# Projecting tokens by all nine taps before the sampling products, in a deformable convolution followed by a mixture of experts

### What does this kernel compute?

```python
om = conv(ln_c(x), w_off) + b_off                 # 27 maps: 9 y, 9 x offsets, 9 masks
sampled = bilinear_sample(ln_c(x), ys, xs) * sigmoid(mask)      # [B, C, 9, 16, 16]
x = x + einsum('bckhw,ock->bohw', sampled, w_dcn)
t = tokens(x)                                     # [4, 256, 64]
g = layer_norm(t)
w = softmax over the top 2 of (g @ Wg + bg)
t = t + sum_e w[e] * (gelu(g @ W1[e] + b1[e]) @ W2[e] + b2[e])  # 8 experts, 64 -> 256 -> 64
```

### Which lines change?

The order of the two products is exchanged. The normalized tokens, transposed (`xnt`, a copy of the bank from which `xpad` is filled), are first multiplied by `w_dcn` of all nine taps, 576 columns: `PA` makes five taps, `PB` four, and `ea` and `eb` evict them into `proj`. The `M` steps multiply `proj` by the sampling matrices of all taps and accumulate in one bank, for each half of the source pixels in a half of the partitions. `xr` adds both halves with the factor 0.5 in two dependent instructions. `se` and `C` are gone. The token order of images 2 and 3 is now that of the others. All step lists and bank homes are new; some copies change between ScalarE and VectorE; the warm-up matmuls, nine ahead of the steps and four after `xnT0`, are thirteen ahead. The position rows are loaded ahead of the gate weight and the biases. The row products (`R`) stay in fp32. The stores to the output at the end keep their order: that which waits for `fin0` first, then those for `fin1.0` and `fin1.1`.

```diff
-WARM = 9
+WARM = 13
+SPLIT = 5
...
 PE_ORDER = (
-    "xnT0 early4 conv0 xnT2 xnT3 omT0 xnT1 conv2 conv3 conv1 R2.0 R2.1 R3.1 T0.0 T0.2 T0.3 R3.0 T0.1 T0.4 omT1 T0.5 T0.8 T0.7 "
-    "T0.6 M0.0 M0.4 M0.1 M0.3 M0.2 T1.0 T1.1 T1.3 T1.5 T1.2 T1.4 T1.7 T1.6 T1.8 M1.0 M1.3 M1.2 M1.4 M1.1 C0.0 C1.0 C0.1 C1.1 M2.2 "
-    "oT1 oT0 M2.0 M2.3 M2.1 M2.4 xT0 xT1 C2.0 M3.0 M3.1 C2.1 gate0 H0.2.0 H0.0.0 H0.1.1 H0.1.0 H0.0.1 H0.2.1 oT2 M3.3 M3.2 wdT0 "
-    "M3.4 C3.0 O0.1 C3.1 sp0.0 sp0.1 H0.3.0 oT3 O0.0 O0.2 xT2 xT3 H0.3.1 gate1 H1.0.0 H1.0.1 H1.1.0 H1.1.1 H1.2.1 wdT1 O0.3 O1.0 "
-    "sp1.0 sp1.1 H1.3.1 H1.2.0 H1.3.0 O1.1 O1.2 O1.3.0 F0 O1.3.1 Fa1.0 Fa1.1 F1.0 F1.1 "
+    "xnT0 conv0 xnT1 PA0 xnT2 xnT3 omT0 conv1 conv2 conv3 R2.1 R2.0 R3.0 omT1 T0.1 T0.0 PB2 PB0 PA1 PA2 T0.3 R3.1 T0.4 T0.2 T0.5 "
+    "T0.7 PB1 M0.0 T0.8 T0.6 T1.0 T1.1 M0.4 M0.1 M0.3 M1.0 M0.2 T1.3 T1.2 T1.6 T1.4 T1.5 T1.7 T1.8 M1.1 M1.4 M1.2 M1.3 M2.0 oT0 "
+    "PA3 oT1 PB3 M2.4 M2.3 M2.1 M2.2 xT1 xT0 M3.0 oT2 gate0 H0.2.0 H0.0.0 H0.1.1 H0.0.1 M3.2 M3.1 M3.3 M3.4 H0.1.0 H0.2.1 oT3 "
+    "wdT0 xT2 O0.0 sp0.0 sp0.1 xT3 O0.2 O0.1 H0.3.0 gate1 H0.3.1 H1.0.1 H1.1.0 H1.0.0 O0.3 H1.1.1 H1.2.1 H1.2.0 wdT1 O1.0 sp1.1 "
+    "H1.3.0 H1.3.1 sp1.0 O1.1 O1.2 F0 O1.3.0 O1.3.1 Fa1.0 Fa1.1 F1.0 F1.1 "
 ).split()
 ACT_ORDER = (
-    "xpl0 om0 xpl2 xpl3 xpl1 tanhm0 abs0 om2 selr0 om3 ay2 al2 tm2 tl2 om1 E0.0 tm3 E0.3 ay3 E0.1 E0.2 tanhm1 E0.5 abs1 E0.7 E0.6 "
-    "se0.0 al3 E0.4 se0.3 E1.0 E1.1 tl3 E1.5 E1.2 se0.1 E1.7 E1.4 E1.8 se1.2 se0.4 se1.1 se1.3 se2.2 se2.3 se2.1 xs1 xs0 se2.4 "
-    "g0.2.0.1 tanhd0 se3.1 g0.0.0.0 g0.2.0.0 g0.0.0.1 g0.1.0.0 g0.1.0.1 g0.1.1.0 g0.1.1.1 g0.2.1.0 se3.3 g0.0.1.1 g0.0.1.0 se3.4 "
-    "wts0 g0.2.1.1 ss0.1 g0.3.0.1 g0.3.0.0 xs2 xs3 g0.3.1.1 g0.3.1.0 g1.0.0.1 g1.0.0.0 g1.0.1.1 tanhd1 g1.0.1.0 g1.1.1.0 g1.1.0.1 "
-    "g1.1.0.0 g1.1.1.1 g1.2.1.1 wts1 g1.2.1.0 ss1.0 ss1.1 g1.2.0.0 g1.2.0.1 g1.3.1.0 g1.3.0.0 g1.3.0.1 g1.3.1.1 "
+    "xpl0 xq0 xpu1 om0 xpl1 xpu2 xpl2 xq2 xpu3 xpl3 tanhm0 abs0 xq3 om1 ea0 om3 tl2 al2 ay2 tm2 ay3 E0.1 eb2 E0.0 eb0 abs1 "
+    "tanhm1 ea2 E0.3 E0.4 ea1 al3 tm3 E0.2 E0.7 E0.5 tl3 E0.8 E0.6 E1.0 E1.1 E1.3 E1.2 E1.4 E1.5 E1.8 E1.6 E1.7 ea3 eb3 xs0 "
+    "g0.2.0.1 g0.2.0.0 g0.0.0.0 g0.1.1.0 selr0 g0.1.1.1 tanhd0 g0.0.1.0 g0.0.0.1 g0.0.1.1 g0.1.0.0 g0.1.0.1 g0.2.1.1 g0.2.1.0 "
+    "xs2 ss0.0 g0.3.0.1 g0.3.0.0 g0.3.1.1 g1.0.1.1 tanhd1 g0.3.1.0 g1.1.0.0 g1.1.0.1 g1.0.0.0 g1.0.0.1 g1.0.1.0 g1.1.1.1 "
+    "g1.1.1.0 g1.2.0.0 g1.2.1.1 wts1 g1.2.0.1 g1.2.1.0 ss1.1 g1.3.0.1 ss1.0 g1.3.0.0 g1.3.1.1 g1.3.1.0 "
 ).split()
 DVE_ORDER = (
-    "stats0 stats1 xn0 base0 xpu0 xn2 xn3 xn1 xpu2 xpu3 pos0 dist0 xpu1 relu0 haty0 pr0.1.0 pr0.0.0 pr0.0.1 pr0.1.1 hr2.0 hr2.1 "
-    "hr2.2 pr0.2.0 pr0.2.1 pr0.4.0 pr0.4.1 pr0.3.0 pr0.3.1 pos1 dist1 E0.8 relu1 haty1 pr1.2.1 pr1.0.0 pr1.0.1 pr1.1.0 hr3.0 "
-    "pr1.1.1 pr1.2.0 pr1.3.0 pr1.3.1 pr1.4.1 pr1.4.0 hr3.1 hr3.2 E1.6 E1.3 se0.2 se1.0 pd2.0 pd2.2 se1.4 pd2.1 pd2.3 xr0 xr1 "
-    "pd2.4 st0 st1 se2.0 lna0 lna1 pd3.0 pd3.1 xr2 se3.0 top0 idx0 pd3.2 pd3.3 wd0 st2 pd3.4 se3.2 lna2 xr3 ss0.0 st3 lna3 tmp0.1 "
-    "tmp0.2 tmp0.0 top1 idx1 wd1 tmp0.3 tmp1.0 tmp1.1 tmp1.2 fin0 tmp1.3.0 tmp1.3.1 fin1.0 fin1.1 "
+    "stats0 stats1 xn0 xpu0 xn1 xn2 xn3 base0 xq1 pos0 dist0 om2 relu0 haty0 pr0.0.1 pr0.2.1 pr0.0.0 hr2.0 pr0.1.1 hr2.1 pos1 "
+    "hr2.2 pr0.1.0 dist1 pr0.2.0 pr0.3.0 relu1 pr0.3.1 haty1 hr3.0 pr0.4.0 pr0.4.1 pr1.0.1 hr3.1 pr1.0.0 eb1 pr1.1.1 hr3.2 "
+    "pr1.1.0 pr1.3.0 pd2.0 pr1.2.0 pr1.3.1 pr1.2.1 pr1.4.0 pr1.4.1 pd2.1 pd2.2 xr0 pd2.3 pd2.4 xr1 st0 st1 lna0 lna1 pd3.0 xr2 "
+    "xs1 pd3.1 top0 pd3.2 st2 pd3.3 pd3.4 idx0 wd0 xr3 lna2 st3 wts0 lna3 ss0.1 fold0 tmp0.2 xs3 tmp0.1 tmp0.0 top1 idx1 tmp0.3 "
+    "wd1 tmp1.0 tmp1.1 tmp1.2 tmp1.3.0 tmp1.3.1 fin1.0 fin1.1 fin0 "
 ).split()
 POOL_ORDER = (
-    "rstd0 rows0 rstd1 sel0 dw3 rstdt0 rstdt1 rstdt2 rstdt3 ya0.1 ya0.2 ya0.3 ya1.1 ya1.2 "
+    "rows0 rstd0 rstd1 sel0 dw3 rstdt0 rstdt1 rstdt2 rstdt3 ya0.1 ya0.2 ya0.3 ya1.1 ya1.2 "
 ).split()
 ORDERS = dict(PE=PE_ORDER, ACT=ACT_ORDER, DVE=DVE_ORDER, POOL=POOL_ORDER)
 HOMES = (
...
-        wdcn = sb("wdcn", [P, CHUNKS, O])
+        wproj = sb("wproj", [P, TAPS * O])
...
+        xnt = sb("xnt", [P, NB, HW])
...
-        smp = sb("smp", [P, NB, CHUNKS, HW])
+        proj = sb("proj", [P, NB, ST, TAPS * O])
...
-                    shape = [W, RPT, len(chunk_taps(q)) * HW]
+                    shape = [RPT, W, len(chunk_taps(q)) * HW]
                     there = hats_spread[b, q]
-                    sp.dma_start(spread_hats[:, i, 0, taps, :], flat[1].unsqueeze(1).broadcast_to(shape)).then_inc(there, 16)
+                    sp.dma_start(spread_hats[:, i, 0, taps, :], flat[1].unsqueeze(0).broadcast_to(shape)).then_inc(there, 16)
                     for s in range(ST):
-                        down = flat[0, s * RPT:(s + 1) * RPT].unsqueeze(0).broadcast_to(shape)
+                        down = flat[0, s * RPT:(s + 1) * RPT].unsqueeze(1).broadcast_to(shape)
...
+                elif kind == "xq":
+                    act.wait_ge(*saved(xpad_low, f"xpl{b}"))
+                    act.wait_ge(*saved(xpad_high, f"xpu{b}"))
+                    act.activation(xnt[:, b, :], bank(f"xnT{b}")[:, 0:HW], ACT.Copy).then_inc(xnt_saved["ACT"], 1)
+                elif kind == "ea":
+                    act.wait_ge(proj_low, upto(f"PA{b}"))
+                    act.activation(proj[:, b, :, 0:SPLIT * O], two_halves(f"PA{b}", SPLIT), ACT.Copy).then_inc(low_saved["ACT"], 1)
+                elif kind == "eb":
+                    act.wait_ge(proj_high, upto(f"PB{b}"))
+                    act.activation(proj[:, b, :, SPLIT * O:], two_halves(f"PB{b}", TAPS - SPLIT), ACT.Copy).then_inc(high_saved["ACT"], 1)
...
-                elif kind == "se":
-                    act.wait_ge(smp_done, upto(f"M{b}.{n[1]}"))
-                    act.activation(smp[:, b, n[1], :], bank(f"M{b}.{n[1]}")[:, 0:HW], ACT.Copy, scale=0.5).then_inc(smp_saved["ACT"], 1)
...
-                dve.wait_ge(proj_done, upto(f"C{b}.1"))
+                dve.wait_ge(smp_done, upto(*(f"M{b}.{q}" for q in range(CHUNKS))))
                 dve.wait_ge(ld_xc, 16)
-                for j in range(NT):
-                    here = xc[i * C:(i + 1) * C, h, j * P:(j + 1) * P]
-                    last = dve.tensor_tensor(here, bank(f"C{b}.0")[j * O:(j + 1) * O, 0:P], here, ALU.add)
-                last.then_inc(xr_ready, 1)
+                here = xc[i * C:(i + 1) * C, h, :]
+                chained(dve.scalar_tensor_tensor(here, bank(f"M{b}.0")[0:O, 0:HW], 0.5, here, ALU.mult, ALU.add))
+                dve.scalar_tensor_tensor(here, bank(f"M{b}.0")[O:2 * O, 0:HW], 0.5, here, ALU.mult, ALU.add).then_inc(xr_ready, 1)
...
-                if kind == "early":
-                    keep_warm(b, banks[3][:, 512:])
-                elif kind == "xnT":
-                    take_bank(step, (xpad_low, upto(f"xpl{b}")), (xpad_high, upto(f"xpu{b}")))
+                if kind == "xnT":
...
+                elif kind in ("PA", "PB"):
+                    low = kind == "PA"
+                    take_two(step, saved(low_saved, f"ea{b}") if low else saved(high_saved, f"eb{b}"))
+                    pe.wait_ge(ld_wproj, 16)
+                    pe.wait_ge(*saved(xnt_saved, f"xq{b}"))
+                    cols = slice(0, SPLIT * O) if low else slice(SPLIT * O, TAPS * O)
+                    for st in range(ST):
+                        rows_ = slice(st * C, (st + 1) * C)
+                        last = pe.matmul(two_banks(step)[:, st * 512:st * 512 + cols.stop - cols.start],
+                                         xnt[rows_, b, st * P:(st + 1) * P], wproj[rows_, cols], start=True, stop=True)
+                    last.then_inc(proj_low if low else proj_high, 1)
...
                     q = n[1]
-                    taps = chunk_taps(q)
-                    take_bank(step, saved(smp_saved, f"se{b}.{q}"))
+                    home = bank(f"M{b}.0")
+                    if q == 0:
+                        take_bank(step, (xr_ready, upto(f"xr{b}")))
+                        pe.wait_ge(*saved(low_saved, f"ea{b}"))
+                        pe.wait_ge(*saved(high_saved, f"eb{b}"))
                     if b in SPREAD:
                         pe.wait_ge(tap_made, upto(f"pd{b}.{q}"))
                     else:
-                        wait_saved(pe, tap_saved, [f"E{b}.{k}" for k in taps])
-                    for st in range(ST):
-                        for place, k in enumerate(taps):
-                            col = place if len(taps) == 2 else st
-                            last = pe.matmul(bank(step)[col * C:(col + 1) * C, 0:HW], xn[:, NT * b + st, 0, :], tap(b, k, st),
-                                             start=(st == 0 or len(taps) == 1), stop=(st == ST - 1 or len(taps) == 1))
+                        wait_saved(pe, tap_saved, [f"E{b}.{k}" for k in chunk_taps(q)])
+                    for k in chunk_taps(q):
+                        for st in range(ST):
```

(135 more changed lines are left out.)

30 lines of the change are left out of this document (16 added, 14 removed).

### What did one profiled run look like?

How to read it: one execution, slowest core, us unless ns; L and a number is a source line. 1 busy time by engine, 2 the same in 40 slices (tenths; PEclk the granted TensorE clock), 3 DMA queues, 4 the chain that set the end, 5 groups by cost and what they waited for, 6 DMA issues and landing times.

```text
span 89.5 us, 1853 instructions
## 1 busy us (share of the span) xinstructions
PE 81.6 (91%) x606; PEld 49.3 (55%) x606; DVE 64.5 (72%) x199; ACT 46.9 (52%) x95; POOL 20.7 (23%) x39
## 2 busy tenths in 40 slices
PE   3988799999999999969938999999999999999970
PEld 3976455599667968836607445644345432433540
DVE  5999989989999999999743999609676713113370
ACT  4101575687946925011500699834358995889000
POOL 7499810000003130006000000300308202300830
PEclk9999999999999999999999999999999999999998
DMA  1520049241979996089999600000000000000012
GB/s 30 166 54 2 2 101 408 88 131 39 293 266 285 298 329 214 2 247 263 281 292 301 203 6 0 7 0 0 0 0 0 0 0 0 0 7 0 0 59 59
DMA packets 7192, 9.92 MB, mean 111 GB/s; under 512 B 1690, under 2 KB 3648, under 8 KB 7184
## 3 DMA queue, kind: packets, MB, share of 16 engines
q1 hardware_dynamic: 6848, 9.42, 35.8%
q0 software_dynamic: 192, 0.30, 1.0%
q10 hardware_dynamic: 144, 0.10, 0.3%
HBM read 8.95 MB, written 0.85 MB: 109 GB/s over the span
## 4 chain that ended last, share of the span: by engine, by line
PE 56%; DVE 19%; DMA 12%; issue 5%; SPq 3%; ACT 1%; POOL 1%; DVEq 0%
PE banks L937 16%; PE banks L948 15%; DMA spread_hats<-hat_rows 6%; DMA hat_rows<-hlast 6%; PE banks L861 5%; DVE front L589 4%; PE banks L875 4%; PE banks L830 3%; DVE xn L699 2%; PE banks L848 2%; SPq L335 2%; PE banks L928 1%; PE banks L886 1%; DVE spread_hats L600 1%; PE banks L919 1%
## 5 line engine op out<-in xcount | busy, mean ns | idle before, releaser
L511 ACT ACTIVATE front<-banks,b_col 128x512 f32<-128x512 f32 x32 | 19.9, 700 | 9.7 <-PE banks L937 6.5
L937 PE MATMUL banks<-x2s,w_sb 64*128 64x512 f32 x64 | 15.2, 608 | 0.0
L948 PE MATMUL banks<-front,w_sb 128*64 128x512 f32 (+1 forms) x72 | 14.7, 549 | 0.0
L770 DVE SCALAR_TENSOR_TENSOR spread_hats<-banks,b_col,spread 128x512 f32<-128x512 f32 (+1 forms) x9 | 6.1, 689 | 9.9 <-PE banks L948 7.3
L600 DVE TENSOR_TENSOR spread_hats<-spread_hats 128x1024 f32<-128x1024 f32 (+1 forms) x10 | 10.9, 1108 | 1.8 <-DMA spread_hats<-hat_rows 1.7
L349 POOL TENSOR_TENSOR rs<-ve,power 128x2 f32<-128x2 f32 (+1 forms) x6 | 5.2, 868 | 29.8 <-DVE ve L639 28.5
L589 DVE TENSOR_TENSOR front<-hats 128x512 f32<-128x512 f32 (+1 forms) x20 | 11.5, 629 | 0.4 <-PE banks L861 0.3
L875 PE MATMUL banks<-spread_hats,xn 128*64 128x256 f32 x72 | 9.0, 384 | 1.7 <-DVE spread_hats L600 1.7
L483 ACT ACTIVATE smp<-banks 128x256 f32<-128x256 f32 x14 | 5.2, 389 | 9.5 <-PE banks L875 9.5
L937 PEld LDWEIGHTS banks<-x2s,w_sb 64*128 64x128 f32 x64 | 5.7, 186 | 6.4 <-issue 2.5
L948 PEld LDWEIGHTS banks<-front,w_sb 128*64 128x64 f32 x72 | 4.9, 137 | 7.7 <-issue 6.2
(11 more groups left out here) (117 smaller groups left out, 102.4 us busy)
## 6 DMA issues: line engine op xcount, KB each, us to landing
spread_hats<-hat_rows SPq DMA_DIRECT2D x24, 256.0 KB, 5.4
w_sb<-in_w SPq DMA_DIRECT2D x2, 512.0 KB, 4.5
spread_hats<-hat_rows SPq DMA_DIRECT2D x6, 128.0 KB, 6.0
xc<-in_x_ch SPq DMA_DIRECT2D x1, 256.0 KB, 5.3
hat_rows<-hrow SPq DMA_DIRECT2D x2, 128.0 KB
hat_rows<-hrow POOLq DMA_DIRECT2D x2, 128.0 KB, 5.5
xt<-in_x_tok SPq DMA_DIRECT2D x1, 192.0 KB, 2.5
wdcn<-in_w_dcn SPq DMA_DIRECT2D x1, 160.0 KB, 2.9
```

The lines of the kernel that those rows point to most:

```text
L511: act.activation(hid[:, m % H_RING, half, c, :], two_banks(f"H{h}.{j}.{c}")[:, half * 512:(half + 1) * 512], ACT.Gelu, bias=b1_col[:, col: ...
L770: dve.scalar_tensor_tensor(part(tmp[:, h, j, :]), part(bank(step_o)[:, :]), b2_col[:, j:j + 1], part(spread[:, h, j, :]), ALU.add, ALU.mul ...
L937: last = pe.matmul(two_banks(step)[:, half * 512:(half + 1) * 512], w1_sb[rows_, j, c * P:(c + 1) * P], x2s[rows_, 2 * h:2 * h + 2, :], st ...
L948: last = pe.matmul(part(bank(step)[O * half:O * half + O, :]), w2_sb[:, j + PAIRS * half, c, :], part(hid[:, (PAIRS * h + j) % H_RING, hal ...
```

### How fast was the old version?

| | us |
|---|---|
| median of three executions | 90.79 |
| lowest, highest | 90.43, 91.28 |
| the profiled execution | 91.28 |
| its span in the profile | 89.5 |
| TensorE (PE) busy | 81.6 (91%) |
| VectorE (DVE) busy | 64.5 (72%) |
| ScalarE (ACT) busy | 46.9 (52%) |
| GpSimd (POOL) busy | 20.7 (23%) |

### What was predicted before the run?

TensorE was taken to bound the kernel, so its work, gaps and tail were summed: -1.2 - 2 + 1 + 1.4 = -0.8, and another 0.4 us less, makes -1.2 us. Predicted 89.6 us, range 87.7 to 91.6.

### Faster or slower?

Slower: a run takes 11.6% more time than it did.

The changed kernel takes 101.89 us (median of 12 executions, 100.59 to 103.67), the kernel before 90.9 us beside it. The ratio is 1.116, 95% interval 1.111 to 1.122: 11 us slower, where 1.2 us faster was forecast.

What follows compares the result with a forecast made beforehand.

Steps and rivals of the forecast that it cites:

- image 3's reads follow those of image 2 without a pause, and this wins 2 us: Hat-row reads, TensorE's gap between 34 and 49 us: rows written sooner, no pause between images, 2 of 2.5 us won.
- The other way out that was named: Front part: crowding projections and evictions delay image 2's rows 3 us, gap remains, 92.3 us; slower by over 1% had 0.23.
- TensorE gains 1.2 us by the projections: TensorE's work: C products of 5.5 us removed, PA and PB of about 4.3 us added, 1.2 us less.
- The middle gap closes by 2 us: TensorE between 34 and 49 us: earlier hat rows and fewer M3 steps before the gate take 2 of 2.5 us.
- GpSimd's position rows hold up the first normalization and all behind it by about 1 us: Kernel start: GpSimd makes position rows before the first reciprocal root, so normalization and all behind start some 1 us later.
- The tail costs 1.4 us, as the first half's addition (`fin0`) comes last: Kernel end: fin0 last on VectorE, its store issued first, all three stores queue behind; 1.4 us on 5.1 us.
- 0.4 us for the shorter way from the last product to the residual: Between M3 and its residual: eviction and projection no longer stand there, another 0.4 us less.

### Why was the prediction wrong?

The main cause of the outcome is the shape of the reads that broadcast the hat rows of images 2 and 3 over the partitions, which came with the new token order. Their outermost count fell from 16 to 8, the share of busy DMA engines from about 1 to 0.53, the rate from some 290 to 200 GB/s, and the last hats of image 3 landed near 61 us; with the old token order put back the reads were over by 48 us. With the old token order alone put back, the changed kernel took 89.04 us instead of 101.89; with the new token order alone, the kernel before took 96.99 us instead of 90.5. With the new token order kept, and the y rows written to DRAM twice so that two reads in three name 16 outermost again, the share from 34 to 49 us was 0.81 and the changed kernel took 98.3 us. So the outermost count is shown to cost time by itself; that it is the whole of the loss is not shown.

- **The step that failed: image 3's reads follow those of image 2 without a pause, and this wins 2 us.** The rows were written sooner (the last write issued at 27.8 us instead of 31.5) and the pause did go, with fast reads too (a share of 0.86 from 34 to 37 us with the old token order put back, 0.34 in the kernel before). But the step took each read to last as long as before. Three lines of the diff change the broadcast from 16 by 8 to 8 by 16, and no term of the sum spoke of them: reads that last some half longer stood at nothing. In the kernel before the DMA engines were full while the reads ran (share and GB/s are the last two columns):

```profile
24.00:30.00 6.00, 5.93 (x54) 4.42 (x49) 5.91 (x12) 4.00 (x11) 0.81 (x1) 1.00 0.93 283
...
44.00:48.00 4.00, 2.25 (x28) 1.55 (x26) 1.41 (x2) 0.57 (x3) 0.00 (x0) 1.00 1.07 300
```

Such a stretch has no slack, and a change to its transfers is the first to be priced. The other way out that was named, 92.3 us by image 2's rows 3 us late and the gap left open, was another mechanism; these two terms on the forecast would give 94.6 us, and the first read began only 0.2 us later.
- **TensorE gains 1.2 us by the projections: it gains nothing.** The nine-tap projections were sized at 4.3 us by the rate of the 512-column expert products. With fast reads they are busy 3.0 us (320 columns) and 2.5 us (256), together 5.5 us, as much as the products with `w_dcn` that they replace, and TensorE as a whole is busy 81.6 us as before. These shorter matmuls last 456 and 413 ns, not 5/8 and a half of the expert products' 608 ns. In the changed kernel it is 6.8 us, by the lower clock. With the old token order put back:

```profile
L918 PE MATMUL banks<-wproj,xnt 64*128 64x320 f32 x16 | 3.0, 456 | 0.0
...
L918 PE MATMUL banks<-wproj,xnt 64*128 64x256 f32 x16 | 2.5, 413 | 0.0
```

- **The middle gap closes by 2 us: right once the reads are fast.** From 34 to 49 us TensorE then lacks 0.3 us instead of 2.5 us. In the changed kernel the gap is 4.8 us instead.
- **GpSimd's position rows hold up the first normalization and all behind it by about 1 us: not so.** It starts at 5.27 us instead of 5.26. TensorE's first transpose of a token block does start later, at 6.44 us instead of 5.93, right behind the warm-up matmuls that now all stand ahead of it, and the first read at 20.9 us instead of 20.6. With the old token order put back they start at 7.07 and 21.5 us, so the size was about right there, for another reason.
- **The tail costs 1.4 us, as the first half's addition (`fin0`) comes last: 1.1 us.** With the old token order, moving this addition alone to its old place gave 87.95 us instead of 89.04, near the edge of the noise, and from the last additions to the end 2.7 us instead of 3.9.
- **0.4 us for the shorter way from the last product to the residual** was not isolated.

With the old token order the number would have been near: the ratio of 0.981 gives 89.1 us on the 90.79 us of the start, 89.6 us was forecast. That is partly luck: the 1.2 us of the projections did not come, and the later start cost TensorE no idle time (2.2 of its first 15 us with the old token order put back, 2.5 us before). The profiled spans, 88.4 and 89.5 us, differ by TensorE's idle time, 6.8 us against 7.9: 2.2 us less in the middle, 1.1 us more at the end.

The clock looks like a second cause on the page (half speed for some 10 us). It follows the waits: it fell in every kernel whose hat rows came at 200 to 250 GB/s, and in none where they came at some 300. How much of the 11 us passes through it is open. TensorE's busy time is 85.5 us against 81.6 us with fast reads, 3.9 us more, and thirteen matmuls that nobody reads, put where TensorE waited, kept the clock up 4 us longer and gave 100.63 us, about 1 us less and not clear of the noise. Waits and clock together make the difference of the two spans, 98.9 and 88.4 us: 13.4 us of idle time instead of 6.8, and the 3.9 us.

### What carries over to other kernels?

A change of token or row order is a change of every DMA that reads or writes in that order: compare the outermost count of both sides before and after, and keep it at 16 or a multiple of it. The Trainium skill says as much under "Rules for kernel authors" of "DMA: Bandwidth & Descriptors": an outermost dimension smaller than 16, such as a leading broadcast, confines the whole DMA to at most that many engines. Here 8 instead of 16 came with a share of 0.53 instead of about 1. In a profile, a DMA share that stands near a half for the whole of a busy stretch, with issues that grow from 0.6 us to 1.2 us, was the sign here.
